# Two gated cross-attention layers on one core: value products of each head respaced, bias product and maxima row moved in layer 2's attention

## Chip, cores and metric

The kernel runs on one core of a Trainium2 chip. The metric is the time of one execution on the device in microseconds, as the median of several runs. Engines: TensorE (PE; PEld is its weight load), VectorE (DVE), ScalarE (ACT), GpSimd (POOL), and SyncE (SP), which here only issues transfers. A profile of one execution gives start and duration of each instruction and the clock that TensorE was granted (0.50 is 1.2 GHz, 1.00 is 2.4 GHz).

## The reference

Two layers act on x (2048 tokens by 256) with a context of 1601 rows by 256:

```python
x = x + tanh(g_xattn[0]) * L0_xattn(layernorm(x), ctx, ctx, mask, ...)   # no softmax: linear in the scores
x = x + tanh(g_ffn[0])   * L0_ffn(layernorm(x), w_gate, w_up, w_down)
x = x + tanh(g_xattn[1]) * L1_xattn(layernorm(x), ctx, ctx, Wq, bq, Wk, bk, Wv, bv, Wo, bo)
x = x + tanh(g_ffn[1])   * L1_ffn(layernorm(x), gate_w, ...)             # 64 experts, 8 chosen a token
```

The change lies in `L1_xattn`, 16 heads of 16 columns:

```python
scores = einsum('bhqd,bhkd->bhqk', Q, K) * scale
attn = softmax(scores, axis=-1)
out = einsum('bhqk,bhkd->bhqd', attn, V)
...
return out @ Wo.T + bo
```

## The kernel before

The program is a row of blocks; inside one, each engine has its own instruction list, written out by hand, and semaphores join them. `front` does layer 1's attention and feed-forward part, projects queries, keys and values of layer 2 and finds the row maxima of head 0. `l1_attention` (L1136) is the softmax attention. `l1_output`, `route_and_share`, `experts` and `combine` follow. A block begins when the one before has ended on all engines.

In `l1_attention` a head's queries and keys are split in a high and a low part and stacked on 48 rows, once on rows 0 to 47 and once from row 64 on; three heads' stacks are held. The work of a head h:

- Row maxima, `row_max` (L1203; product at L1216). For each of 16 query tiles four products over 402 keys each (some keys twice) go to PSUM banks 3 to 6 in turn, from the stack's upper rows. VectorE reduces each to one column (L1304); a product waits until the bank's last reduction is done (`mx_used`). A pair of them is one step `m` of TensorE's loop; a head has NE = 32 pairs. They are made one head ahead.
- The maxima row. VectorE takes the maximum of four, negated (L1309), and turns it (L1313). SyncE stores it by four small transfers as row 48 of the query stack (`put_max`, L1176, issue at L1180), so that the score product subtracts it.
- Scores, `scores` (L1219; product at L1227): transposed, 128 keys by 512 queries, NX = 52 a head, in banks 0 to 2 in turn, from the stack's lower rows. ScalarE takes the exponential of each into one of four `probs` buffers of four scores each (L1283).
- Values, `values` (L1230; products at L1241): a group for each of KT = 13 key chunks, four products of 32 columns by 512 queries, side by side in the array and accumulated in bank 7. Each product is two records in the trace, so a group is 8 records.
- Output turn, `finish` (L1287): VectorE turns bank 7 (L1292) and makes the reciprocal of the sums (L1294); POOL multiplies (L1341) and copies the value columns of the head after next but one (L1325).

TensorE's order is that of the loop over `m`: two row maxima, each with a score beside it, a further score where due, and then value groups that are due. Scores come 52 to 32 pairs. LEAD is NE + 6, so a head's first score comes when six pairs of the next head's row maxima are made. A value group of chunk c is due once the count of scores issued reaches `NB * chunks + NB + PV_LAG`, with twice PV_LAG (4) for chunk 0 of a head; `chunks` counts groups over all heads and NB is 4.

The output bias is made once: bv Wo + bo, spread over 128 rows, is a product of TensorE (L1252, L1253) in bank 7 behind the first pair of row maxima, from weights that SyncE loads at the block's start (L1183 to L1185) and from a copy that POOL spreads (L1335). ScalarE scales it (L1277) before its first exponential, and POOL adds it to x (L1338). SyncE clears `front`'s semaphores (L1187) between these loads and head 0's `put_max`. The first activation with Exp brings a table load (ACT_TABLE_LOAD).

Of the kernel before, what the change touches and what calls it, by code (L numbers as in the profile page):

```python
# [10 lines left out]
ACT = mybir.ActivationFunctionType  # L11
# [5 lines left out]
D = 256  # L17
NT = T // P
DC = D // P
S2 = 1601  # L20
KT = -(-S2 // P)
SK = KT * P
LAST = S2 - (KT - 1) * P
NH = 16
# [3 lines left out]
NB = T // BLK  # L28
# [238 lines left out]
NE = 2 * NT  # L267
# [5 lines left out]
LEAD = NE + 6  # L273
PV_LAG = 4
# [847 lines left out]
def load_queries(sp, h, stack, q_d, loaded, c0=0, c1=T):  # L1122
    rows = slice(h * HD, (h + 1) * HD)
    for r in (UP, 0):
        for i, part in enumerate((0, 0, 1)):
            sp.dma_start(stack[r + i * HD:r + (i + 1) * HD, c0:c1].bitcast(F32), q_d[part][rows, c0:c1]).then_inc(loaded, 16)
# [9 lines left out]
def l1_attention(nc, a, VA, q_d, k_d, QS, KS, mx, stack_loaded, late_loaded, old_sems):  # L1136

    X, bank, ON = a["X"], a["bank"], a["XN"]
    with ExitStack() as ctx:
        k = Core(nc, ctx)  # L1140
# [19 lines left out]
        wo = k.sb("wo_raw", [P, DC, D])  # L1160
        bv = k.sb("b_v", [P, DC])
        bv_all = k.sb("b_v_all", [P, DC, P])
        bo = k.sb("b_o1", [1, D])
        one = k.sb("one1", [1, P])
        ob = k.sb("out_bias", [P, D])
        ob_loaded = k.sem("a_ob_loaded")
        ob_set = k.sem("a_ob_set")
        ob_ps = k.sem("a_ob_ps")
        ob_ready = k.sem("a_ob_ready")
        biased = k.sem("a_biased")  # L1170
        mneg_zero = k.sem("a_mneg_zero")

        with nc.Block() as block:
            @block.sync
            def _(sp):
                def put_max(h):  # L1176
                    sp.wait_ge(mt_ready, h + 1)
                    row = QS[h % STACKS][ROW_M:ROW_M + 1, :].bitcast(F32).rearrange("o (t g q) -> o t g q", g=4, q=32)
                    for quarter in range(4):
                        sp.dma_start(row[:, :, quarter, :],  # L1180
                                     mturn[h % 2][32 * quarter:32 * quarter + NT, :]).then_inc(mrow_loaded[h % 2], 16)

                sp.dma_start(bv[:], a["b1v"]).then_inc(ob_loaded, 16)  # L1183
                sp.dma_start(bo[:], a["b1o"].rearrange("(o n) -> o n", o=1)).then_inc(ob_loaded, 16)
                sp.dma_start(wo[:], a["w1o"].rearrange("(c p) n -> p c n", p=P)).then_inc(ob_loaded, 16)  # L1185
                for sem in old_sems:
                    sp.sem_clear(sem)  # L1187
                put_max(0)
                for h in range(1, NH):
                    put_max(h)  # L1190
                    if h + STACKS - 1 < NH:
                        sp.wait_ge(exp_ready, NX * h)
                        n = h + STACKS - 1
                        load_queries(sp, n, QS[n % STACKS], q_d, stack_loaded[n % STACKS])
                        load_keys(sp, n, KS[n % STACKS], k_d, stack_loaded[n % STACKS])
                for i in range(STACKS):
                    sp.wait_ge(late_loaded[i], 96)
                    sp.wait_ge(stack_loaded[i], 192 * len(range(i, NH, STACKS)))
                for i in range(2):
                    sp.wait_ge(mrow_loaded[i], 64 * NH // 2)  # L1200

            @block.tensor
            def _(pe):  # L1203
                def row_max(m, half):
                    h, e = divmod(m, NE)
                    t, part = divmod(e, 2)
                    if half == 0:
                        if e == 0:
                            pe.wait_ge(stack_loaded[h % STACKS], 192 * (h // STACKS + 1))
                        if h < STACKS and e == 2 * (NT - BLK // P):  # L1210
                            pe.wait_ge(late_loaded[h], 96)
                    piece = 2 * (m - NE) + half
                    if piece >= 4:
                        pe.wait_ge(mx_used, piece - 3)
                    keys = KEYS_OF[2 * part + half]
                    pe.matmul(bank[MBANK + piece % 4][:, 0:KW], QS[h % STACKS][UP:UP + ROW_M, t * P:(t + 1) * P],  # L1216
                                   KS[h % STACKS][UP:UP + ROW_M, keys:keys + KW], start=True, stop=True).then_inc(mx_ready, 1)

                def scores(x):  # L1219
                    h, i = divmod(x, NX)  # L1220
                    c, qb = divmod(i, NB)
                    if i == 0:
                        pe.wait_ge(mrow_loaded[h % 2], 64 * (h // 2 + 1))
                    if x >= SBANKS:
                        pe.wait_ge(exp_ready, x - SBANKS + 1)
                    n = ROW_M + 1
                    pe.matmul(bank[x % SBANKS][:], KS[h % STACKS][0:n, c * P:(c + 1) * P],  # L1227
                              QS[h % STACKS][0:n, qb * BLK:(qb + 1) * BLK], start=True, stop=True).then_inc(score_ready, 1)

                def values(user):  # L1230
                    h, c = divmod(user, KT)
                    if c == 0:
                        pe.wait_ge(vh_ready, h + 1)
                        if h:
                            pe.wait_ge(ot_ready, h)
                        else:
                            pe.wait_ge(ob_ready, 1)
                    pe.wait_ge(exp_ready, NB * user + NB)
                    probs = PB[user % PBS][:].rearrange("p (t q) -> p t q", q=P)
                    for g in range(4):  # L1240
                        last = pe.matmul(bank[7][32 * g:32 * g + 32, :], VH[h % 3][:, c, :],  # L1241
                                         probs[:, :, 32 * g:32 * g + 32], start=c == 0, stop=c == KT - 1)
                    last.then_inc(pv_done, 1)

                for m in range(NE, LEAD):
                    for half in range(2):
                        row_max(m, half)
                    if m == NE:
                        pe.wait_ge(ob_loaded, 48)
                        pe.wait_ge(ob_set, 1 + DC)  # L1250
                        for j in range(DC):
                            pe.matmul(bank[7][:, 0:D], bv_all[:, j, :], wo[:, j, :], start=j == 0, stop=False)  # L1252
                        pe.matmul(bank[7][:, 0:D], one[:], bo[:], start=False, stop=True).then_inc(ob_ps, 1)  # L1253
                x = 0
                chunks = 0
                for m in range(LEAD, NE * NH + LEAD):
                    until = min((m - LEAD + 1) * NX // NE, NX * NH)
                    for half in range(2):
                        if m < NE * NH:
                            row_max(m, half)  # L1260
                        if x < until:
                            scores(x)
                            x += 1
                    while x < until:
                        scores(x)
                        x += 1
                    while chunks < KT * NH and NB * chunks + NB + PV_LAG * (2 if chunks % KT == 0 else 1) <= x:
                        values(chunks)
                        chunks += 1
                while chunks < KT * NH:  # L1270
                    values(chunks)
                    chunks += 1

            @block.scalar
            def _(s):
                s.wait_ge(ob_ps, 1)
                s.activation(ob[:], bank[7][:, 0:D], ACT.Copy, scale=a["gates"][:, 2:3]).then_inc(ob_ready, 1)  # L1277
                for x in range(NX * NH):
                    user, qb = divmod(x, NB)
                    if qb == 0 and user >= PBS:  # L1280
                        s.wait_ge(pv_done, user - PBS + 1)
                    s.wait_ge(score_ready, x + 1)
                    s.activation(PB[user % PBS][:, qb * BLK:(qb + 1) * BLK], bank[x % SBANKS][:], ACT.Exp,  # L1283
                                 scale=1 / HD ** 0.5).then_inc(exp_ready, 1)

            @block.vector
            def _(v):  # L1287
                def finish(h):
# [4 lines left out]
                    v.wait_ge(ot_ready, h + 1)  # L1293
                    v.reciprocal(rec[h % 2][:], OT[h % 2][:, :, HD:VW]).then_inc(rec_ready, 1)  # L1294

                v.memset(mneg[:].bitcast(F32), 0.0).then_inc(mneg_zero, 1)
                v.wait_ge(mneg_zero, 1)
                finished = 0
# [978 lines left out]
```

## Time and profile before

| | |
|---|---|
| median of 3 runs (range) | 1640.89 us (1630.01 to 1647.91) |
| the profiled execution | 1642.63 us |
| its span, first to last instruction | 1640.7 us |
| mean granted clock | 0.873 |
| `front`, up to | 276.8 us |
| `l1_attention` | 276.8 to about 879 us |
| rest | about 879 to 1640.7 us |
| busy in the whole span | PE 1331.8, DVE 1082.7, ACT 804.5, POOL 476.1 us |

A timeline row gives the start, the duration, the engine, the line, the operation, output and input with the shapes, the number of instructions merged in it, and in brackets the engine's idle time before it with what ended it. TensorE's matmuls are pipelined, so a row's duration is not the time in which it holds the queue; the distance between starts is that.

### The profile page before, as it was taken

How to read it: one execution, taken by the hardware profiler on the slowest of the kernel's cores; microseconds unless marked ns; L12 is line 12 of the kernel's file. 1: busy time of each engine (PE TensorE's matmuls, PEld its weight loads, DVE VectorE, ACT ScalarE, POOL GpSimd, SP SyncE). 2: the span in 40 equal slices, each digit the busy share in tenths (PEclk: the TensorE clock that was granted, in tenths of full speed). 3: DMA queues.
4: the chain of work that ended last, by engine and by line, in shares of the span. 5: the costliest groups of instructions: out<-in, count | busy, mean ns of one | idle time of the engine just before them, and what ended most of it. 6: DMA issues, size and time to landing. Idle time of an engine off the chain costs nothing. (4 is left out here: it accounts for less than half of the span.)

```text
span 1640.7 us, 26285 instructions
## 1 busy us (share of the span) xinstructions
PE 1331.8 (81%) x7639; PEld 906.1 (55%) x7640; DVE 1082.7 (66%) x2457; ACT 804.5 (49%) x1629; POOL 476.1 (29%) x490
## 2 busy tenths in 40 slices
PE   6879868999999999999997788667787776878820
PEld 4768755444444444444434568566777666767710
DVE  5665647998998888888834698654444444444539
ACT  3334431777777777776774437443433334343410
POOL 1323321200000000000000450356566555565650
PEclk8889985899999999988999799888888998997865
DMA  9011431033222222333000200343333334343347
GB/s 356 21 42 43 99 70 47 14 49 45 36 36 36 36 36 39 51 45 43 1 1 7 90 14 1 111 122 118 110 120 96 99 98 136 96 127 94 99 178 318
DMA packets 61892, 130.50 MB, mean 80 GB/s; under 512 B 15988, under 2 KB 41559, under 8 KB 58264
## 3 DMA queue, kind: packets, MB, share of 16 engines
q1 hardware_dynamic: 44244, 74.85, 19.6%
q0 software_dynamic: 14592, 44.85, 9.0%
q10 hardware_dynamic: 2980, 9.84, 1.5%
q8 instruction: 42, 0.69, 0.2%
q14 instruction: 34, 0.28, 0.1%
HBM read 97.11 MB, written 32.24 MB: 79 GB/s over the span
## 5 line engine op out<-in xcount | busy, mean ns | idle before, releaser
L1304 DVE TENSOR_REDUCE row_max<-banks 128x1 f32<-128x402 f32 x960 | 475.1, 566 | 65.4 <-PE banks L1216 64.2
L1283 ACT ACTIVATE probs<-banks 128x512 f32<-128x512 f32 x832 | 431.3, 605 | 159.2 <-PE banks L1227 159.0
L1227 PE MATMUL banks<-q_stacks,k_stacks 49*128 49x512 f32 x832 | 323.2, 467 | 9.2 <-ACT probs L1283 9.2
L1216 PE MATMUL banks<-k_stacks,q_stacks 48*128 48x402 f32 x960 | 308.0, 416 | 15.5 <-DVE row_max L1304 9.7
L1216 PEld LDWEIGHTS banks<-k_stacks,q_stacks 48*128 48x128 f32 x960 | 173.7, 196 | 236.0 <-DVE row_max L1304 203.8
L1241 PE MATMUL banks<-probs,v_head 128*32 128x512 f32 x1664 | 240.1, 660 | 0.0
L1936 POOL DMA_INDIRECT choice_rows_d<-e_y,e_put_index x150 | 155.7, 1038 | 125.5 <-ACT e_y L2049 52.8
L1923 POOL DMA_INDIRECT slot_rows<-token_rows_d,e_take_index x148 | 153.3, 1036 | 86.2 <-DVE e_weight L2065 44.9
L1341 POOL TENSOR_TENSOR xn<-out_turned,recip 128x256 f32<-128x256 f32 x16 | 9.9, 620 | 569.4 <-DVE recip L1294 569.4
L1227 PEld LDWEIGHTS banks<-q_stacks,k_stacks 49*128 49x128 f32 x832 | 146.0, 193 | 41.4 <-ACT probs L1283 38.3
L2094 DVE TENSOR_TENSOR e_h_lo<-banks,e_h_hi 88x512 fp32r<-88x512 f32 x74 | 50.7, 685 | 116.8 <-ACT e_h_hi L2034 82.5
L2042 ACT ACTIVATE e_silu<-banks 128x176 f32<-128x176 f32 x148 | 42.7, 315 | 167.0 <-remote 89.6
L2101 DVE SCALAR_TENSOR_TENSOR e_h<-e_silu,e_weight,banks 128x176 f32<-128x176 f32 x148 | 55.1, 395 | 102.4 <-ACT e_silu L2042 77.5
L222 PE MATMUL banks<-e_down_hi,e_h_hi 88*128 x296 | 89.2, 301 | 39.4 <-DVE e_h_lo L2094 21.9
L222 PE MATMUL banks<-e_gu_hi,slot_t_hi 128*128 x296 | 117.9, 398 | 0.0
L1980 PE MATMUL banks<-ident,e_h 128*88 128x128 f32 x296 | 54.5, 315 | 70.8 <-DVE e_h L2101 52.6
L223 PE MATMUL banks<-e_gu_lo,slot_t_hi 128*128 x296 | 108.2, 366 | 0.0
L224 PE MATMUL banks<-e_gu_hi,slot_t_lo 128*128 x296 | 107.7, 364 | 0.0
L222 PEld LDWEIGHTS banks<-e_down_hi,e_h_hi 88*128 88x128 f32 x296 | 58.0, 196 | 50.4 <-issue 50.3
L2049 ACT COPY e_y<-banks 128x512 f32<-128x512 f32 x74 | 44.0, 594 | 83.9 <-remote 42.9
L223 PE MATMUL banks<-e_down_lo,e_h_hi 88*128 x296 | 84.9, 287 | 0.0
L224 PE MATMUL banks<-e_down_hi,e_h_lo 88*128 x296 | 84.6, 286 | 0.0
(355 smaller groups left out, 2400.1 us busy)
## 6 DMA issues: line engine op xcount, KB each, us to landing
e_gu_raw<-in_w1gu SPq DMA_DIRECT2D x28, 352.0 KB
choice_rows<-choice_rows_d SPq DMA_DIRECT2D x8, 1024.0 KB, 22.7
choice_rows<-choice_rows_d ACTq DMA_DIRECT2D x8, 1024.0 KB, 21.5
k_stacks<-keys_hi SPq DMA_DIRECT2D x64, 104.0 KB, 7.2
q_stacks<-queries_hi SPq DMA_DIRECT2D x52, 128.0 KB, 4.2
e_down_raw<-in_w1down SPq DMA_DIRECT2D x28, 176.0 KB
k_stacks<-keys_lo SPq DMA_DIRECT2D x32, 104.0 KB, 7.0
q_stacks<-queries_lo SPq DMA_DIRECT2D x26, 128.0 KB, 4.9
```

Source lines behind the costliest of these rows:

```text
L222: pe.matmul(out, lh, rh, start=start, stop=False)
L223: pe.matmul(out, lh, rl, start=False, stop=False)
L224: return pe.matmul(out, ll, rh, start=False, stop=stop)
L1216: pe.matmul(bank[MBANK + piece % 4][:, 0:KW], QS[h % STACKS][UP:UP + ROW_M, t * P:(t + 1) * P], KS[h % STACKS][UP:UP + ROW_M, keys:keys + ...
L1227: pe.matmul(bank[x % SBANKS][:], KS[h % STACKS][0:n, c * P:(c + 1) * P], QS[h % STACKS][0:n, qb * BLK:(qb + 1) * BLK], start=True, stop=Tr ...
L1241: last = pe.matmul(bank[7][32 * g:32 * g + 32, :], VH[h % 3][:, c, :], probs[:, :, 32 * g:32 * g + 32], start=c == 0, stop=c == KT - 1)
L1283: s.activation(PB[user % PBS][:, qb * BLK:(qb + 1) * BLK], bank[x % SBANKS][:], ACT.Exp, scale=1 / HD ** 0.5).then_inc(exp_ready, 1)
L1304: v.tensor_reduce(mx[:, e // 2, 2 * (e % 2) + half:2 * (e % 2) + half + 1], bank[MBANK + piece % 4][:, 0:KW], AX_X, ALU.max).then_inc(mx_u ...
L1923: g.indirect_dma_start(XS[place][:, q, :], None, dram["rows"], bass.IndirectOffsetOnAxis(ap=index[:, q:q + 1], axis=0), bounds_check=T - 1 ...
L1936: g.indirect_dma_start(dram["choices"], bass.IndirectOffsetOnAxis(ap=index[:, column + q:column + q + 1], axis=0), Y[rows][:, q, :], None, ...
L1980: last = pe.transpose(bank[3][0:HALF, (2 * j + q) * P:(2 * j + q + 1) * P], H[:, q, j * HALF:(j + 1) * HALF], a["ident"][:])
L2101: last = v.scalar_tensor_tensor(H[:, q, :], SG[:, q, :], weight[:, half, q:q + 1], bank[1 + q][:, INNER:2 * INNER], ALU.mult, ALU.mult)
```

## The change

Four edits in `l1_attention`:

1. A value group's due count. Chunk 0 keeps its lag of 8 scores and chunks from 4 on keep 4; chunks 1, 2 and 3 now have 7, 6 and 5 in place of 4.
2. The bias product is issued behind the fifth step of the main loop (`m == LEAD + 4`), at the eighth score, and ScalarE's scaling before its ninth exponential.
3. `put_max(0)` stands ahead of the three loads and of the clearing of semaphores on SyncE.
4. ScalarE begins with an exponential of one element, which VectorE sets to zero, so that the table load comes with it.

```diff
@@ block.sync
+                put_max(0)
                 sp.dma_start(bv[:], a["b1v"]).then_inc(ob_loaded, 16)
                 sp.dma_start(bo[:], a["b1o"].rearrange("(o n) -> o n", o=1)).then_inc(ob_loaded, 16)
                 sp.dma_start(wo[:], a["w1o"].rearrange("(c p) n -> p c n", p=P)).then_inc(ob_loaded, 16)
                 for sem in old_sems:
                     sp.sem_clear(sem)
-                put_max(0)
@@ block.tensor
                 for m in range(NE, LEAD):
                     for half in range(2):
                         row_max(m, half)
-                    if m == NE:
-                        pe.wait_ge(ob_loaded, 48)
-                        pe.wait_ge(ob_set, 1 + DC)
-                        for j in range(DC):
-                            pe.matmul(bank[7][:, 0:D], bv_all[:, j, :], wo[:, j, :], start=j == 0, stop=False)
-                        pe.matmul(bank[7][:, 0:D], one[:], bo[:], start=False, stop=True).then_inc(ob_ps, 1)
...
+                    if m == LEAD + 4:
+                        pe.wait_ge(ob_loaded, 48)
+                        pe.wait_ge(ob_set, 1 + DC)
+                        for j in range(DC):
+                            pe.matmul(bank[7][:, 0:D], bv_all[:, j, :], wo[:, j, :], start=j == 0, stop=False)
+                        pe.matmul(bank[7][:, 0:D], one[:], bo[:], start=False, stop=True).then_inc(ob_ps, 1)
                     while x < until:
                         scores(x)
                         x += 1
-                    while chunks < KT * NH and NB * chunks + NB + PV_LAG * (2 if chunks % KT == 0 else 1) <= x:
+                    while chunks < KT * NH and NB * chunks + NB + PV_LAG + max(0, PV_LAG - chunks % KT) <= x:
                         values(chunks)
                         chunks += 1
@@ block.scalar
-                s.wait_ge(ob_ps, 1)
-                s.activation(ob[:], bank[7][:, 0:D], ACT.Copy, scale=a["gates"][:, 2:3]).then_inc(ob_ready, 1)
+                s.wait_ge(exp_zero, 1)
+                s.activation(warm[:], warm[:], ACT.Exp).then_inc(warmed, 1)
                 for x in range(NX * NH):
+                    if x == 2 * NB:
+                        s.wait_ge(ob_ps, 1)
+                        s.activation(ob[:], bank[7][:, 0:D], ACT.Copy, scale=a["gates"][:, 2:3]).then_inc(ob_ready, 1)
@@ block.vector
+                v.memset(warm[:], 0.0).then_inc(exp_zero, 1)
                 v.memset(mneg[:].bitcast(F32), 0.0).then_inc(mneg_zero, 1)
```

Line numbers in the changed kernel are three to eighteen higher from here on. TensorE's list from the first two value groups of head 0 on, before (L1216 row maximum, L1227 score, L1241 value products, four to a group):

```order
L1227 MATMUL banks<-q_stacks,k_stacks 128x512
L1241 MATMUL banks<-probs,v_head 32x512 x8
L1216 MATMUL banks<-k_stacks,q_stacks 128x402
L1227 MATMUL banks<-q_stacks,k_stacks 128x512
L1216 MATMUL banks<-k_stacks,q_stacks 128x402 x2
L1227 MATMUL banks<-q_stacks,k_stacks 128x512
L1216 MATMUL banks<-k_stacks,q_stacks 128x402
L1227 MATMUL banks<-q_stacks,k_stacks 128x512
L1241 MATMUL banks<-probs,v_head 32x512 x4
```

and in the changed kernel (L1219 row maximum, L1230 score, L1244 value products):

```order
L1230 MATMUL banks<-q_stacks,k_stacks 128x512
L1244 MATMUL banks<-probs,v_head 32x512 x4
L1219 MATMUL banks<-k_stacks,q_stacks 128x402
L1230 MATMUL banks<-q_stacks,k_stacks 128x512
L1219 MATMUL banks<-k_stacks,q_stacks 128x402 x2
L1230 MATMUL banks<-q_stacks,k_stacks 128x512
L1219 MATMUL banks<-k_stacks,q_stacks 128x402
L1230 MATMUL banks<-q_stacks,k_stacks 128x512
L1244 MATMUL banks<-probs,v_head 32x512 x4
```

The second group moved behind two pairs of row maxima. The third follows after two more pairs, and in the changed kernel this is what stands from the third group on:

```order
L1244 MATMUL banks<-probs,v_head 32x512 x4
L1219 MATMUL banks<-k_stacks,q_stacks 128x402
L1230 MATMUL banks<-q_stacks,k_stacks 128x512
L1219 MATMUL banks<-k_stacks,q_stacks 128x402
L1230 MATMUL banks<-q_stacks,k_stacks 128x512
L1244 MATMUL banks<-probs,v_head 32x512 x4
```

The third and the fourth group have one pair between them, where there were three.

SyncE's list at the block's start, before (L1180 the maxima row, L1187 clearing):

```order
L1183 DMA b_v<-in_b1v 128x2
L1184 DMA b_o<-in_b1o 1x256
L1185 DMA wo_raw<-in_w1o 128x2x256
L1187 ISA x66
L1180 DMA q_stacks<-row_max_turned 1x16x32 x8
```

and in the changed kernel (L1183 the maxima row, L1191 clearing):

```order
L1183 DMA q_stacks<-row_max_turned 1x16x32 x4
L1187 DMA b_v<-in_b1v 128x2
L1188 DMA b_o<-in_b1o 1x256
L1189 DMA wo_raw<-in_w1o 128x2x256
L1191 ISA x66
L1183 DMA q_stacks<-row_max_turned 1x16x32 x4
```

The first head's four stores moved ahead of 69 instructions; the second head's stayed behind them.

## Rows read from the trace of the kernel before

**Rows 1.** Page, costliest groups: count | busy us, mean ns | idle before, what ended it

```profile
L1304 DVE TENSOR_REDUCE row_max<-banks 128x1 f32<-128x402 f32 x960 | 475.1, 566 | 65.4 <-PE banks L1216 64.2
L1283 ACT ACTIVATE probs<-banks 128x512 f32<-128x512 f32 x832 | 431.3, 605 | 159.2 <-PE banks L1227 159.0
```

**Rows 2.** Timeline of VectorE, 329 to 816 us

```profile
329.98 0.70 DVE L1292 STREAM_TRANSPOSE out_turned<-banks 128x512 f32<-128x512 f32 x1
...
366.76 0.71 DVE L1292 STREAM_TRANSPOSE out_turned<-banks 128x512 f32<-128x512 f32 x1
...
371.49 4.93 DVE L1304 TENSOR_REDUCE row_max<-banks 128x1 f32<-128x402 f32 x10 [0.89 <-PE banks L1216]
...
401.62 0.71 DVE L1292 STREAM_TRANSPOSE out_turned<-banks 128x512 f32<-128x512 f32 x1
...
407.90 5.00 DVE L1304 TENSOR_REDUCE row_max<-banks 128x1 f32<-128x402 f32 x10 [2.44 <-PE banks L1216]
...
478.98 2.02 DVE L1304 TENSOR_REDUCE row_max<-banks 128x1 f32<-128x402 f32 x4 [2.15 <-PE banks L1216]
...
509.45 0.70 DVE L1292 STREAM_TRANSPOSE out_turned<-banks 128x512 f32<-128x512 f32 x1
...
546.99 0.71 DVE L1292 STREAM_TRANSPOSE out_turned<-banks 128x512 f32<-128x512 f32 x1
...
553.97 2.03 DVE L1304 TENSOR_REDUCE row_max<-banks 128x1 f32<-128x402 f32 x4 [3.15 <-PE banks L1216]
556.29 2.99 DVE L1304 TENSOR_REDUCE row_max<-banks 128x1 f32<-128x402 f32 x6 [0.29 <-PE banks L1216]
559.45 4.93 DVE L1304 TENSOR_REDUCE row_max<-banks 128x1 f32<-128x402 f32 x10 [0.16 <-PE banks L1216]
...
809.74 0.70 DVE L1292 STREAM_TRANSPOSE out_turned<-banks 128x512 f32<-128x512 f32 x1
```

**Rows 3.** Timeline of TensorE around value groups, 369 to 371 and 549 to 560 us

```profile
369.14 1.92 PE L1241 MATMUL banks<-probs,v_head 128*32 128x512 f32 x16
...
371.00 0.45 PE L1216 MATMUL banks<-k_stacks,q_stacks 48*128 48x402 f32 x1
...
549.66 3.64 PE L1241 MATMUL banks<-probs,v_head 128*32 128x512 f32 x16
...
553.23 0.70 PE L1216 MATMUL banks<-k_stacks,q_stacks 48*128 48x402 f32 x1
...
554.81 0.16 PEld L1241 LDWEIGHTS banks<-probs,v_head 128*32 128x32 f32 x8 [0.41 <-ACT probs L1283]
...
557.96 1.07 PE L1241 MATMUL banks<-probs,v_head 128*32 128x512 f32 x8
558.96 0.45 PE L1216 MATMUL banks<-k_stacks,q_stacks 48*128 48x402 f32 x1
...
559.89 1.06 PE L1241 MATMUL banks<-probs,v_head 128*32 128x512 f32 x8
```

**Rows 4.** Windows: length, busy us (count) of PE, PEld, DVE, ACT, POOL, clock, DMA share, GB/s

```profile
404.50:407.90 3.40, 3.40 (x20) 1.10 (x14) 0.96 (x3) 0.27 (x1) 0.00 (x0) 0.50 0.81 113
...
510.35:517.10 6.75, 6.17 (x27) 2.33 (x27) 3.59 (x9) 2.51 (x5) 0.95 (x2) 0.50 0.76 90
517.10:547.00 29.90, 29.07 (x193) 13.16 (x191) 28.42 (x60) 23.61 (x47) 0.00 (x0) 1.00 0.17 26
```

**Rows 5.** Timeline of the attention's start, all engines, 276 to 289 us

```profile
280.98 2.05 PE L1252 MATMUL banks<-wo_raw,b_v_all 128*128 128x256 f32 x4 [3.17 <-POOL b_v_all L1335]
281.76 2.53 SPq L1180 DMA_DIRECT2D q_stacks<-row_max_turned  x4
...
284.11 4.49 PE L1216 MATMUL banks<-k_stacks,q_stacks 48*128 48x402 f32 x10
...
284.85 12.66 DVE L1304 TENSOR_REDUCE row_max<-banks 128x1 f32<-128x402 f32 x26 [6.27 <-PE banks L1216]
...
288.38 0.79 PE L1227 MATMUL banks<-q_stacks,k_stacks 49*128 49x512 f32 x1
```

**Rows 6.** Timeline of the last head, ScalarE behind its first value groups

```profile
852.34 1.57 ACT L1283 ACTIVATE probs<-banks 128x512 f32<-128x512 f32 x3 [3.03 <-PE banks L1227]
```

More of the change, by code:

```diff
@@ L1170, in l1_attention @@
         biased = k.sem("a_biased")
+        warm = k.sb("exp_warm", [1, 1])
+        exp_zero = k.sem("a_exp_zero")
+        warmed = k.sem("a_warmed")
         mneg_zero = k.sem("a_mneg_zero")
```

## The prediction

> **What bounds the kernel now.** I read the page's list of costliest groups first [rows 1]. In layer 2's attention VectorE makes 960 row-max reductions (475.1 us) and ScalarE 832 exponentials (431.3); TensorE feeds both. VectorE waits only 65.4 us in all, nearly all of it for the row-max products, so it is the engine closest to being full: 475.1 / 960 = 0.49 us a reduction, 64 of them a head = 31.7 us, plus the two turns. Whatever makes VectorE wait here is on the path; ScalarE's 159.2 us of waiting are not, while row maxima are being made.
>
> Next, VectorE in order of time [rows 2]. The interval from one head's output turn (L1292) to the next is a head's period: 366.76 to 401.62 is 34.86, 401.62 to 438.12 is 36.50, 509.45 to 546.99 is 37.54, and from there to 809.74 seven more come to 262.75, 37.54 each. From 329.98 to 809.74 thirteen periods are 479.76 us, mean 36.90. The waits explain the difference. Each head has one large wait, six reductions after the turn: 2.32 us in head 0, then 2.46, 0.89, 2.44, 0.88, 2.15, and nine times 3.15 or 3.16, 39.5 us in 15 heads (one row of each kind stands there).
>
> TensorE in order of time says what it is [rows 3]. The large wait begins where the stream issues the first two value groups of a head with nothing between: 16 records. With a full clock they hold the queue from 369.14 to 371.00, 1.86 us; at half clock from 549.66 to 553.23, 3.57. VectorE then has three row-max banks in hand, 3 x 0.49 = 1.46 us of work, and starves. A single group at full clock holds it 1.00 us (557.96 to 558.96); with 0.49 to the next row maximum it is just not covered. Four row maxima with their scores follow in 0.93 us (558.96 to 559.89), so group plus four row maxima take 1.93 us against VectorE's 4 x 0.49 = 1.96: just hidden.
>
> Last the granted clock [rows 4]: 0.50 (1.2 GHz) in 404.5 to 407.9 and in 510.35 to 517.10, 1.00 (2.4 GHz) behind it. Before both TensorE had been short of work: row maxima and scores alone, and a pause while VectorE made the turn at 401.62 and 509.45. So three forms of a head exist: full clock (wait 0.9), a short low stretch (2.15 to 2.46) and a long one (3.15).
>
> **Spaced value groups.** Counted in pairs of row maxima from the head's first score product, groups 0 to 4 stood behind pairs 7, 7, 9, 12, 14 (numbered from 0) and now stand behind 7, 9, 11, 12, 14; the rest is unmoved. The number of matmuls is the same. So TensorE's work from the first group to the fifth is unchanged (five groups, 14 row maxima), and the gain can only be the time that it stands idle for free banks between pairs 9 and 12 in the old order, after the buffer had run empty at pair 7. Step by step, for 14 reductions behind group 0:
> - Full clock. Group 0 from 369.14 to 370.13, next row maximum ready 0.49 later, 370.6; VectorE runs dry at 370.60: wait 0.1. Groups 1 and 2 at 1.93 us spacing cost nothing. Groups 2 and 3 have two row maxima between, 0.5 us: 1.0 + 0.5 + 1.0 + 0.5 against what VectorE has: a wait of about 0.4. The 14th ends at 378.0 instead of 378.6 (ten from 371.49 in 4.93, 0.16, four more): 0.6 gained.
> - Long low stretch. Group 0 from 549.66 to 551.44; row maximum ready 0.74 later (553.23 to 553.97 in the row), 552.18, a wait of 1.36. Four row maxima at half clock 1.2 us (553.23 to 554.81 less the 0.41 wait for ScalarE), group 1 from 552.64 to 554.4, ready 555.1, a wait of 0.96. Then as above with 0.3 at group 3. The 14th ends at 560.3 instead of 559.45 + 4 x 0.49 = 561.4. About 1.0 gained.
> - Short low stretch, in the same way from group 0 at 404.00: two waits of about 0.6 and 0.4 at group 3 in place of 2.44 and 0.16, 0.95 gained.
>
> With the forms as they fell: 2 x 0.6 + 3 x 0.95 + 9 x 1.0 + 0.9 (head 0) = 14 us.
>
> The forms need not fall as they did. Nine long heads in a row stand exactly 37.53 apart, so the low stretch comes back at the same place in each; a head one us shorter can't keep that step unless the clock moves too. Where the periods were uneven, the five waits of heads 1 to 5 were two of 0.9 and three of 2.15 to 2.46, none long. With this mix and the new lengths (34.86 - 0.6 = 34.26; 36.5 - 0.95 = 35.55) the mean period is 0.4 x 34.26 + 0.6 x 35.55 = 35.03, 1.87 below 36.90, over 15 heads 28 us. Bounds of the term: 14, and 15 x (36.90 - 34.26) = 40 if all heads kept the full clock. I take 20, between 14 and 28.
>
> Nothing is newly late. Probability buffers: ScalarE's chunk 6 needs group 2, which now comes behind score 19 instead of 16, still ahead of 24. The output turn waits for group 12, unmoved.
>
> **Start of the attention** [rows 5]. In the old order SyncE issues three loads and clears 66 semaphores before the maxima row, whose first store issues at 281.76 though the turned row was there at 277.42. TensorE meanwhile stops after two row maxima for the bias product: 280.98 to 284.11, with weights from a DMA and a POOL copy; VectorE waits 6.27 us. The first score is at 288.38. In the new order twelve row maxima run from 276.8, and the four stores issue from about 277.6 to 280.1 and land 1.7 us later, 281.8. The thirteenth row maximum needs the ninth reduction, 277.51 + 9 x 0.49 = 281.9. So the first score is at 282.0, 6.4 us earlier; store and reductions are there together. The bias product is then paid in the stream behind the eighth score: 3.13 us of TensorE at half clock plus 0.7 to the next maximum less 1.46 in hand = 2.3. Net 4.1. Were the clock full there, its cost would be about half of that and the net 5.5. Its weights issue behind the stores at about 281 and take, with the copy, as long as now (277.5 to 280.98), 284.5, before TensorE arrives at about 286.5. ScalarE's table load (1.28 us) moves ahead; both before and after it lies under other waits, 0. The bias copy of 0.47 stands between exponentials that wait for TensorE anyway, 0. POOL's 11 us of additions start some 5 us later and end at about 301; nobody needs POOL before the first output turn at 330, 0. VectorE's extra memset, 0.09.
>
> **Last head** [rows 6]. No row maxima are left and ScalarE (0.52 an exponential) sets the pace; the pair of groups at 848.35 made it wait 3.03. One group costs about 1.1 there and the second 0.9, with 0.2 at groups 2 and 3: 0.8 gained.
>
> **The sum.** 20 + 4.1 + 0.8 = 25. The profiled execution took 1642.63 with a span of 1640.7, so 1.9 lie around the span; 1642.6 - 25 = 1618. The median of the runs, 1640.89, is 1.7 below that execution, well inside their own spread of 1630 to 1648; a change of 1% (16 us) is about what a measurement can tell from none.
>
> The Trainium skill (TensorE: Matmul & The Clock Gate, section on a second HAM failure mode, depth-cycling of PSUM) says that small idle times of the engine between groups of matmuls, from cycling through PSUM banks, can make the clock swing between its levels. It speaks against breaking the run of 16 records up. By it the sum would be that of the last rival. The trace disagrees so far: in 517.1 to 547.0, with spaced groups and waits for banks, the clock is 1.00 [rows 4].
>
> **Rivals.**
> - Only the waits shorten; the low stretches fall where they did. 14 + 4.9 = 19, 1624. For it: the nine equal periods. Against it: the step that they share is lost.
> - The groups' spacing gives nothing: the wait moves to groups 2 and 3 and to the scores queued with them, since TensorE's work between groups 0 and 4 is unchanged. Only start and end remain, 4.9, 1638. For it: scores wait for ScalarE in the same queue, as the 0.41 at 554.81 shows, and hold up row maxima behind them. Against it: in the old order TensorE has room later, since the six reductions from 556.29 take 2.99 us and the group and six row maxima beside them need less.
> - All heads keep the full clock: 40 + 4.9, 1598. For it: head 1 did with the same turn and the same idle time. Against it: the idle time that comes before the fall is untouched.
> - Slower: a low stretch lasts longer because the 16 records, 3.57 us without a break, are what brings the full clock back (517.1 comes shortly behind them). At half clock a group with four row maxima takes 1.75 + 1.2 = 2.95 against 1.96; another stretch of 6.75 us costs 2.3 a head more. 36.6 + 2.3 = 38.9, 2.0 above 36.90, 15 x 2.0 = 30, less 4.9: 1668. It decides from 0.35 us a head beyond today's mean on. Against it: TensorE stays busy with row maxima between the groups at half clock, because it is then behind.
>
> **How the numbers follow.** Forecast 0.50 (its own range 1608 to 1630), waits only 0.20, nothing from the spacing 0.14, all full 0.10, longer low stretches 0.06. Below 1624.5 lie 0.45 of the forecast, 0.10 of the second case and 0.10 of the fourth: faster 0.65. Slower 0.06, the rest 0.29. The range 1604 to 1636 leaves out about half of the third case, most of the fourth and the last.
>
> **What would show it.** The first score at about 282; VectorE's wait of 6.27 gone and one of about 2.3 five us later; in full-clock heads no wait above 0.5 and a period of about 34.3; in heads with a low stretch two waits of 1.0 to 1.4 and a period below 36.7; a mean period near 35.5; and no two heads in a row with 37.5. A mean period above 36.5 with waits of 2 us, or stretches of half clock longer than 7 us, would prove me wrong. Stages before 276 and behind the attention should keep their lengths within 2 us.

## The result, and the profile after

The changed kernel is slower: 1661.01 us (1654.93 to 1671.54, 10 runs) against 1644.64 (1629.33 to 1656.95), ratio 1.0128 with a 95% interval of 1.0088 to 1.0169. 1618 was forecast. Ratios and intervals here are of the fast executions, those within 1.5% of the fastest of their kernel, while medians are of all (their ratio is 1.0100, 16.4 us). Yet its first profile belongs to an execution of 1640.15 us, about 15 us below the shortest of the ten timed ones, and its attention is the shorter: from VectorE's first instruction of the block to the last output turn 587.9 us, against 600.8 before. So the first profile cannot show the loss. A second profile of the same kernel did.

The prediction's sign for the other stages, that they keep their lengths within 2 us, did not hold: the attention began at 280.96 us instead of 276.84, and behind its last output turn lay 769.2 us instead of 763.1, with unchanged code in both places. Over the fourteen profiles of this case the first number lies between 276.8 and 282.0 and the second between 758.4 and 771.0. That is why 13 us less in the attention are only 2.5 us less in the execution, and why lengths inside the attention are compared below.

First what the prediction named, in the first profile. Start of the block, all engines (timeline):

```profile
280.94 5.42 PE L1219 MATMUL banks<-k_stacks,q_stacks 48*128 48x402 f32 x12 [1.50 <-PEq L449]
...
281.62 2.53 SPq L1183 DMA_DIRECT2D q_stacks<-row_max_turned  x4
...
286.15 0.79 PE L1230 MATMUL banks<-q_stacks,k_stacks 49*128 49x512 f32 x1
...
291.25 2.07 PE L1265 MATMUL banks<-wo_raw,b_v_all 128*128 128x256 f32 x4
...
295.14 2.99 DVE L1311 TENSOR_REDUCE row_max<-banks 128x1 f32<-128x402 f32 x6 [2.76 <-PE banks L1219]
```

These answer to [rows 5]. The first score comes 5.2 us after the first row maximum; it was 11.6 (276.8 to 288.38). The wait of 6.27 is gone and one of 2.76 at the bias product stands in its place.

VectorE, a head without a low stretch and a later one with a long one (timeline, to [rows 2]):

```profile
366.21 7.99 DVE L1311 TENSOR_REDUCE row_max<-banks 128x1 f32<-128x402 f32 x16
374.81 4.93 DVE L1311 TENSOR_REDUCE row_max<-banks 128x1 f32<-128x402 f32 x10 [0.60 <-PE banks L1219]
...
547.65 0.71 DVE L1298 STREAM_TRANSPOSE out_turned<-banks 128x512 f32<-128x512 f32 x1
...
552.94 2.03 DVE L1311 TENSOR_REDUCE row_max<-banks 128x1 f32<-128x402 f32 x4 [1.45 <-PE banks L1219]
556.44 3.01 DVE L1311 TENSOR_REDUCE row_max<-banks 128x1 f32<-128x402 f32 x6 [1.47 <-PE banks L1219]
560.05 4.93 DVE L1311 TENSOR_REDUCE row_max<-banks 128x1 f32<-128x402 f32 x10 [0.60 <-PE banks L1219]
...
585.13 0.71 DVE L1298 STREAM_TRANSPOSE out_turned<-banks 128x512 f32<-128x512 f32 x1
```

At full clock the large wait is gone (sixteen reductions in one piece) and 0.60 is left, at the place where groups 2 and 3 stand one pair apart. With a long low stretch three waits of 1.45, 1.47 and 0.60 make 3.52, where 3.15, 0.29 and 0.16 made 3.60: nothing gained. TensorE in the same low stretch (timeline; the last row is its weight load):

```profile
549.14 0.45 PE L1219 MATMUL banks<-k_stacks,q_stacks 48*128 48x402 f32 x1 [0.70 <-DVE row_max L1311]
...
549.61 0.70 PE L1219 MATMUL banks<-k_stacks,q_stacks 48*128 48x402 f32 x1
...
550.34 1.93 PE L1244 MATMUL banks<-probs,v_head 128*32 128x512 f32 x8
552.20 0.70 PE L1219 MATMUL banks<-k_stacks,q_stacks 48*128 48x402 f32 x1
...
553.84 1.94 PE L1244 MATMUL banks<-probs,v_head 128*32 128x512 f32 x8
...
553.84 0.20 PEld L1244 LDWEIGHTS banks<-probs,v_head 128*32 128x32 f32 x8 [0.47 <-ACT probs L1289]
```

A row maximum takes 0.45 at full clock and 0.70 at half, so the clock falls between 549.14 and 549.61, before group 0.

The period is 37.48 (547.65 to 585.13), as before, and it recurs: eight of the 13 periods from head 0's turn on are above 37. Their mean is 36.54, against 36.90 before and 35.0 forecast.

The large term is in the last head. Its length is the step between the last two output turns, here in the changed kernel's first profile and then in its second:

```profile
837.34 0.72 DVE L1298 STREAM_TRANSPOSE out_turned<-banks 128x512 f32<-128x512 f32 x1 [8.46 <-PE banks L1244]
838.09 0.25 DVE L1300 RECIPROCAL recip<-out_turned 128x16 f32<-128x16 f32 x1
868.85 0.72 DVE L1298 STREAM_TRANSPOSE out_turned<-banks 128x512 f32<-128x512 f32 x1 [30.50 <-PE banks L1244]
```

31.5 us there. In the second profile, an execution of 1658.01 us, the step is 49.7. Windows of the last head (length, busy us and count of PE, PEld, DVE, ACT, POOL, clock, DMA share, GB/s), first profile:

```profile
841.00:868.00 27.00, 25.87 (x141) 8.59 (x144) 0.00 (x0) 21.85 (x43) 0.00 (x0) 1.00 0.00 1
```

second profile:

```profile
844.00:888.00 44.00, 44.00 (x138) 13.87 (x141) 0.00 (x0) 22.40 (x43) 0.00 (x0) 0.50 0.00 0
```

Nearly the same instructions (141 and 138 matmul records, 43 exponentials in both), 27 us at 2.4 GHz or 44 us at 1.2. At half clock TensorE is without a gap in its records, and still the clock does not come back for the rest of the head. The second profile's timeline shows why the head is so much longer there:

```profile
847.02 1.65 PE L1230 MATMUL banks<-q_stacks,k_stacks 49*128 49x512 f32 x3
...
848.59 1.93 PE L1244 MATMUL banks<-probs,v_head 128*32 128x512 f32 x8
850.46 1.65 PE L1230 MATMUL banks<-q_stacks,k_stacks 49*128 49x512 f32 x3
851.35 1.57 ACT L1289 ACTIVATE probs<-banks 128x512 f32<-128x512 f32 x3 [1.93 <-PE banks L1230]
852.03 1.93 PE L1244 MATMUL banks<-probs,v_head 128*32 128x512 f32 x8
```

Three scores take 1.57 us and a group 1.87 (848.59 to 850.46), so ScalarE, 0.52 us an exponential, waits 1.93 at such a group (22.40 us busy of 44.00). TensorE has become the bound.

### The profile page after: what moved, and what is told of

Same layout as the page of the kernel before. It is cut to its first block and busy times, and to the rows that moved or that the text cites. A ratio compares the mean times of both kernels' runs of the same rounds, so it can differ in the third digit from the quotient of the medians.

```text
span 1638.1 us, 26287 instructions
## 1 busy us (share of the span) xinstructions
PE 1332.2 (81%) x7639; PEld 906.9 (55%) x7640; DVE 1085.5 (66%) x2458; ACT 806.8 (49%) x1630; POOL 477.4 (29%) x490
## 5 line engine op out<-in xcount | busy, mean ns | idle before, releaser
L1230 PE MATMUL banks<-q_stacks,k_stacks 49*128 49x512 f32 x832 | 321.2, 466 | 9.2 <-ACT probs L1289 9.2
L1219 PE MATMUL banks<-k_stacks,q_stacks 48*128 48x402 f32 x960 | 305.6, 414 | 14.4 <-DVE row_max L1311 9.8
L1219 PEld LDWEIGHTS banks<-k_stacks,q_stacks 48*128 48x128 f32 x960 | 173.6, 197 | 246.0 <-DVE row_max L1311 234.3
L1244 PE MATMUL banks<-probs,v_head 128*32 128x512 f32 x1664 | 238.0, 646 | 0.0
L1230 PEld LDWEIGHTS banks<-q_stacks,k_stacks 49*128 49x128 f32 x832 | 145.6, 194 | 40.3 <-ACT probs L1289 38.8
```

## The experiments

**The same kernel again, and each half of the change.** Edit of `spacing_only`, on the kernel before; `start_only` is the changed kernel with this line as it was.

```diff
-while chunks < KT * NH and NB * chunks + NB + PV_LAG * (2 if chunks % KT == 0 else 1) <= x:
+while chunks < KT * NH and NB * chunks + NB + PV_LAG + max(0, PV_LAG - chunks % KT) <= x:
```

> The changed kernel once more, for a second profile. Its profiled execution took 1640 us at a granted clock of 0.871, its timed ones 1655 to 1672 at 0.853 to 0.862. Theory A (the low clock stretches of a head last longer in most executions, so the loss lies in the attention): a profiled execution near 1660 has an attention of 610 to 625 us in place of 590, with waits of the kind seen at 515.49 and 518.97 in more heads or longer ones. Theory B (the attention is shorter, as in the first profile, and the loss lies behind it): attention 588 to 595 us, and the rest behind it 780 us or more in place of 767.

> The kernel before with the new due counts of value groups alone. Theory A (spacing costs clock): 1.2 to 1.6% slower than before, 1662 to 1668 us where before is 1644. Theory B (the start's edits are to blame): within 0.4% of before or 0.5% faster. Theory C (neither alone; where the attention ends against the clock's changes decides): anything within 1%, with spread.

> The changed kernel with the old due counts, so only the bias product, the maxima row and the table load are moved. Theory A: 0.2 to 0.4% faster than before (3 to 7 us, by the first score about 5 us sooner after the block's start and a wait of 2.8 us later). Theory B: 1 to 1.5% slower.

Measured (ratio to before, 95% interval): the changed kernel again 1.0104 (1.0057 to 1.0151), spacing alone 1.003 (0.9989 to 1.0072), start alone 0.998 (0.9953 to 1.0006). The start's edits are harmless or a small gain. The spacing alone is not shown to be slower either: its interval holds 1 and overlaps that of both together. So A's 1.2 to 1.6% for the spacing did not come, nor B's 1 to 1.5% for the start; what fits both runs is C, neither alone. The executions spread accordingly: 1658.01 to 1668.72 us with both, 1639.20 to 1665.32 with the spacing alone, 1637.90 to 1649.83 with the start alone.

No theory had named the place. In the second profile the attention is 612.7 us, as A asked, but its 13 periods have a mean of 36.75, near the first profile's 36.54: 2.7 us. The last head has 18.2, and the period before it 2.9. The last head was also long in the profiles of spacing alone (49.6) and of start alone (49.7), so the old order can fall into it as well. From the profile of start alone, VectorE:

```profile
474.52 0.70 DVE L1298 STREAM_TRANSPOSE out_turned<-banks 128x512 f32<-128x512 f32 x1
...
479.25 4.93 DVE L1311 TENSOR_REDUCE row_max<-banks 128x1 f32<-128x402 f32 x10 [0.90 <-PE banks L1219]
...
509.43 0.71 DVE L1298 STREAM_TRANSPOSE out_turned<-banks 128x512 f32<-128x512 f32 x1
```

Here the old order's periods alternate between 34.9 and 36.5, mean 35.50. The eight equal periods of 37.5 (nine of the large waits) in the first profile of before, on which I had based the old order's mean, are one course of several.

**More work for TensorE in the last head.** If theory D (the last head's clock) is right, TensorE kept as busy there as in the others should get its clock back. The edit issues row-max products in the steps where none are due, whose results nobody reads; the outputs don't change.

```diff
                     for half in range(2):
                         if m < NE * NH:
                             row_max(m, half)
+                        elif half < 2:      # after_fill1: half < 1
+                            filler(m, half)
```

> The changed kernel with two row-max products more a step while the last head runs, on the upper rows of the array and into banks that nobody reads, so that TensorE works there as in the other heads. Theory D (in most executions the last head runs at half clock from end to end, 49.7 us as in three of the profiles, and the additional products bring the clock back): last head 32 to 38 us in the profile, median near 1646 to 1650 in place of 1661. Theory A (the other 15 heads carry the loss): last head no shorter in the median, 1659 to 1664.

> The kernel before with the same additional products in its last head. Theory D with a last head that is at half clock in about half of its executions: 0.3 to 0.6% faster than before, median 1638 to 1643, with a smaller spread. Theory A: same as before or slower by 1 to 3 us.

> The changed kernel with the old due counts and the additional products in the last head. Theory D: 10 to 17 us below start_only, 1628 to 1634. Theory A: 1644.

> As after_fill2 with one additional product a step. If half of the work is enough to bring the clock back, the last head takes 32 to 36 us and the median is within 2 us of after_fill2; if not, it is near 1661.

Measured on one chip, where before has 1639.44: the changed kernel with two products a step 0.9996 (0.9967 to 1.0026), with one 1.0021 (0.9977 to 1.0066), the kernel before with two 0.9923 (0.9877 to 0.9968), the start's edits alone with two 0.995 (0.9914 to 0.9987). The changed kernel without added work was not run on this chip; against its ratios of 1.0104 and 1.0128 elsewhere, added work takes 1.1 to 1.3% off and brings it level with before. In the start's edits alone it takes 0.3% (0.998 to 0.995, with intervals that overlap), far from the 10 to 17 us expected, which suggests that the long last head of that kernel's profile is not its usual one. The kernel before kept its spread (1616.14 to 1650.05 us), where a smaller one was expected. The profile of the changed kernel with two products has a last head of 34.5 us. In its timeline of TensorE the clock is half at 847.84, and behind that group the next row maximum shows full speed:

```profile
847.84 1.94 PE L1252 MATMUL banks<-probs,v_head 128*32 128x512 f32 x8
849.71 0.45 PE L1227 MATMUL banks<-k_stacks,q_stacks 48*128 48x402 f32 x1
...
850.65 1.07 PE L1252 MATMUL banks<-probs,v_head 128*32 128x512 f32 x8
851.64 0.45 PE L1227 MATMUL banks<-k_stacks,q_stacks 48*128 48x402 f32 x1
```

One product a step is not always enough: in its profile, the longest of its executions (1654.50), the last head has 49.2 us and the clock is 0.54 from 840 to 888, while its fastest execution has 1624.35, so it is perhaps enough in some. Its median, 1641.95, is neither within 2 us of the two products' 1635.06 nor near 1661.

Theory D holds: work added in the last head alone takes the loss away. Whether a rest remains depends on how the runs are taken. By the ratios the changed kernel with two products (0.9996) is 0.7% behind the kernel before with two (0.9923), but the latter figure is that of the seven shortest of twelve executions; the medians of all twelve are the same, 1635.06 us both. By medians the added work is worth 1.3% in the changed kernel (1.0100 to 0.9973) and 0.3% in the kernel before (to 0.9973), and the difference is the whole loss. Neither figure is sharp, with executions that spread over 15 us (changed, two products) and 34 us (before, two products). The mean periods do not decide it: with groups 1 to 3 at the changed kernel's places seven profiles have 36.3 to 37.0, with the old order five have 35.5 to 37.2.

**Two more profiles.**

> The kernel before, a second profile. Theory D (the last head has two forms, at full clock 33 us and at half clock near 50, and the old order falls in the long one less often than the changed one): either form may show, with the execution's time higher by about 16 us with the long one. If the period of 37.5 us in nine heads was an accident of the first profile, the mean period is below 36.6.

> The changed kernel, a third profile. Theory D: last head near 50 us, since twelve of thirteen timed executions lie 15 us and more above the one whose last head took 31.5; mean period 36.5 to 36.8 as in all profiles with spaced groups.

The kernel before: 1651.46 us, last head 33.35, mean period 37.19, so the 37.5 was no accident: it came in ten of 13 periods this time. The changed kernel: 1664.26 us, last head 49.8 as expected, mean period 37.01, a little above the range. The execution of 1651.46 us also shows that a long time alone does not mean a long last head. So of three profiles of the changed kernel two have the long last head and of two of the kernel before none.

**Keep the clock from falling in the other heads.** In both orders five pairs of row maxima (3 to 7) pass without a value group, and in them lies the turn. `early_turn` is after_fill2 with:

```diff
-while chunks < KT * NH and NB * chunks + NB + PV_LAG + max(0, PV_LAG - chunks % KT) <= x:
+while chunks < KT * NH and NB * chunks + NB + (6, 6, 5, 5)[min(chunks % KT, 3)] <= x + (chunks % KT > 3):
...
-                    if m == LEAD + NE * (finished + 1) + 4:
+                    if m == LEAD + NE * (finished + 1) + 3:
```

`groups_early` has the first of the two lines alone, `turn_early` the second alone.

> after_fill2 with the output turn one pair of row maxima earlier on VectorE and value groups 0 to 3 behind pairs 6, 8, 10 and 12, so no two groups stand nearer than two pairs and the stretch without a group is one pair shorter. Theory E (that stretch is what lowers the clock in each head): mean period 34.5 to 35.5 in place of 36.8 and a median 15 to 30 us below after_fill2, 1605 to 1620. Rival (the clock falls all the same, only the wait of 0.6 at the two neighbouring groups goes): 5 to 8 us below, 1627 to 1631.

> after_fill2 with value groups 0 to 3 behind pairs 6, 8, 10, 12 and the output turn where it was, behind pair 4. Theory E (the length of the stretch without a group lowers the clock): mean period near 34.7 as in early_turn, ratio to before 0.98 to 0.985. Theory F (the turn's place counts, the pause of TensorE while VectorE turns): mean period above 36, ratio 0.99 to 0.995.

> after_fill2 with the turn behind pair 3 and the groups behind pairs 7, 9, 11, 12. Theory E: mean period 36.5 to 37, ratio 0.998 to 1.002. Theory F: mean period below 35.2, ratio 0.98 to 0.985.

Measured: both 0.9815 (0.9775 to 0.9854), groups alone 0.9822 (0.9772 to 0.9873), turn alone 1.0004 (0.9968 to 1.004). Mean periods 34.74, 34.46 and 36.31. The groups' places decide, and moving the turn makes no difference that can be told from noise (0.9996 without). That is theory E's side, though with the turn alone the mean period is a little below its 36.5 to 37. One rival is left: the first line makes the stretch without a group one pair shorter and also puts groups 2 and 3 two pairs apart, and no run has one without the other. For the stretch speaks where the clock falls: at 549.6 us at the latest in the changed kernel's rows above, and in the kernel before, whose groups 2 and 3 stand three pairs apart, between these two row maxima:

```profile
547.12 0.44 PE L1216 MATMUL banks<-k_stacks,q_stacks 48*128 48x402 f32 x1
...
548.46 0.70 PE L1216 MATMUL banks<-k_stacks,q_stacks 48*128 48x402 f32 x1 [0.69 <-DVE row_max L1304]
```

Both times that is in the stretch without a group, ahead of group 0.

The windows from 330 to 835 us, in the profiles of turn alone and then of groups alone:

```profile
330.00:835.00 505.00, 486.10 (x3074) 206.18 (x3074) 449.37 (x930) 377.28 (x724) 11.97 (x25) 0.94 0.26 36
```

```profile
330.00:835.00 505.00, 492.85 (x3243) 217.79 (x3243) 447.01 (x929) 394.35 (x764) 12.91 (x27) 1.00 0.26 36
```

The granted clock in that stretch is 1.00 instead of 0.94 (0.93 in the profile of after_fill2). A head of groups alone, VectorE:

```profile
500.15 0.71 DVE L1308 STREAM_TRANSPOSE out_turned<-banks 128x512 f32<-128x512 f32 x1
500.89 0.25 DVE L1310 RECIPROCAL recip<-out_turned 128x16 f32<-128x16 f32 x1
501.06 7.83 DVE L1321 TENSOR_REDUCE row_max<-banks 128x1 f32<-128x402 f32 x16
509.47 4.93 DVE L1321 TENSOR_REDUCE row_max<-banks 128x1 f32<-128x402 f32 x10 [0.58 <-PE banks L1219]
...
534.53 0.71 DVE L1308 STREAM_TRANSPOSE out_turned<-banks 128x512 f32<-128x512 f32 x1
```

The wait of 0.6 is still there, although groups 2 and 3 stand two pairs apart: it is not those two neighbours that make it, and which wait does was not tested. This version, 1604.96 us (1601.39 to 1607.87, 6 runs) beside 1638.07, is 1.8% faster than the kernel before, and its attention takes 560.9 us.

## Why the prediction was wrong, step by step

- **Start: right.** 6.4 us sooner to the first score, 6.4 measured (11.6 to 5.2); 2.3 for the bias product, 2.76 measured. Net 3.6 for 4.1, and the run with these edits alone points the same way (0.998), though its interval holds 1.
- **Full-clock heads: half of the gain.** From 34.86 the forecast was 34.26, and 34.55 to 34.60 were measured: 0.3 us a head gained for 0.6. The wait put down to groups 2 and 3 was 0.6 for 0.4, and it stayed 0.58 when they stood two pairs apart. Heads with a short low stretch went from 36.5 to 36.0, 0.5 gained for 0.95.
- **Long low stretch: wrong.** The step that failed is group 0 "from 549.66 to 551.44" and above all the four row maxima in 1.2 us. A single group at half clock holds the queue 1.86 us (550.34 to 552.20), more than half of 3.57, and its wait was 1.45 for 1.36. Before group 1 TensorE waits 0.47 for ScalarE, a wait that the sum had left out, so that 1.64 us pass (552.20 to 553.84). Group 1's wait was 1.47 for 0.96 and the third 0.60 for 0.3. The 1.0 us a head came out as 0.1.
- **The mix of forms: wrong.** "A head one us shorter can't keep that step" fell with it: the head was not shorter. In all seven profiles with that spacing the periods climb from 36.0 to 37.0 or 37.2 and by smaller steps toward 37.5, and stay there for some heads, until one of 36.0 or the end of the row maxima. So the step was kept. The 20 us were 5 in the first profile (13 periods of 0.37).
- **The last head: the term that decided.** I had put it at 0.8 us gained, read from one profile in which it ran at full clock but for one low stretch. It has a second form, 16 to 18 us longer, and no row of the one trace of before showed it. For the form that I knew the gain was 1.8 (33.3 to 31.5) for 0.8: in the first profile the clock did not fall there at all. Nor was the period before it in the sum as a case of its own; it went from 34.6 to 31.6.
- **Rivals.** "Slower: a low stretch lasts longer because the 16 records are what brings the full clock back" had the direction, 0.06 of the chance, and the wrong place: I looked for it in the fifteen heads where row maxima fill the gaps between groups, and argued it away by them. The last head has no row maxima. (Its sum starts from 36.6 us a head, which no row gives; from the 36.90 of today it would have been 1672.) Both profiles of before have there a low stretch that ends with the run of 16 records (848.35 to 851.81, and 853.96 to 857.41 in the second). That the run is what ends it is not shown: in start alone the same 16 records (831.44 to 835.01) ran at half clock and the clock stayed low for the head. The rows stand below.
- The rule of the Trainium skill that I set against the change (TensorE: Matmul & The Clock Gate, section on a second HAM failure mode) speaks of a clock that swings between its levels with small gaps. In the heads before the last the clock does swing here, in most of them once a head, but with the 16 records together as well as with them broken up, and with the groups spaced and earlier it is 1.00. The long last head differs from the rule: TensorE's records have no gap there and the clock does not swing, it stays at 1.2 GHz.

TensorE at the run of 16 records in the last head, in the kernel before and then in start alone (timeline):

```profile
848.35 3.52 PE L1241 MATMUL banks<-probs,v_head 128*32 128x512 f32 x16
851.81 0.96 PE L1227 MATMUL banks<-q_stacks,k_stacks 49*128 49x512 f32 x3
```

```profile
828.27 3.24 PE L1230 MATMUL banks<-q_stacks,k_stacks 49*128 49x512 f32 x6 [0.56 <-ACT probs L1289]
831.44 3.64 PE L1244 MATMUL banks<-probs,v_head 128*32 128x512 f32 x16
835.01 1.65 PE L1230 MATMUL banks<-q_stacks,k_stacks 49*128 49x512 f32 x3
```

Three scores take 0.96 behind the first run and 1.65 behind the second. A difference that the rows do show: the clock fell with the run's start in the kernel before and in the scores ahead of it in start alone.

What stays open: why the changed kernel's last head is long so often, and how often each kernel's is. The timed executions fit with nearly always in the changed kernel: all ten lie at 1655 us and up with a mean granted clock of 0.853 to 0.862, its execution with 31.5 us in the last head at 1640 with 0.871. Yet the second profile, with the long last head, has 0.867, so neither time nor clock names the cause by itself. The 0.3 to 0.8% that the additional products gave the kernel before suggest that it happens there too. Open is also whether a rest of the loss lies outside the last head, which of the two things that the earlier groups changed keeps the clock up, and whether that version needs the additional products.

## What to carry to other kernels

Where TensorE's clock has two levels in one stage, one profile is one course of several. Compare the profiled execution's time with the timed ones before building a sum on it, and take a second profile where the runs spread by more than the change. Look for the stretch in which TensorE has least to do, give it work or move work there: here three groups one pair of row maxima earlier took the ratio from 0.9996 to 0.9822 (on two chips, each against before), while the change as made, which evens the groups out and leaves that stretch, took it to 1.0128. And price the tail of a pipeline by itself, since the work that keeps the clock up in the middle is missing there.

## What the runs showed of the hardware

- A stage can have two lasting speeds for the same instructions: the last head in 31.5 us (clock 1.00; 33.3 with one low stretch) or in 49.6 to 49.8 us (clock 0.50 in 44 of them), with TensorE's records without a gap in the slow one.
- More matmuls can be faster: 76 products without use, two a step, took 1.1 to 1.3% off the changed kernel, by ratios on different chips.
- Two value groups issued together hold the queue less than twice one: 1.86 us for two at full clock against 1.00 each, 3.57 at half against 1.86 each.
